# Routing weights moved beside the shared expert's up weights, in a decoder block on eight cores

## The chip, the cores and the metric

The kernel runs on the 8 cores of one Trainium2 chip. Every core works on its own: core 2b + h computes the 128 tokens of half h of sequence b, and there is no exchange between cores. The metric is the device time in microseconds of the slowest core; lower is better.

## The reference

The input is `x` of 4 sequences, 256 tokens, 256 columns, in float32. The program is

```python
x = x + 0.5 * ffn(layernorm(x))     # first layer, L = 0
x = x + gla(layernorm(x))           # cumulative sums of phi(k) * v and phi(k)
x = x + 0.5 * ffn(layernorm(x))     # second layer, L = 1, the same weights
```

and `ffn` is a transformer block with attention of 16 heads of 128 and a mixture of experts. The part that the change touches:

```python
h = rmsnorm(x, ln2_w); t = h.reshape(-1, 256)
logits = t @ gate_w.T                       # gate_w: 16 x 256, one row per expert
probs = softmax(logits); topv, topi = top_k(probs, 6); topv = topv / sum(topv)
hh = silu(t @ eg_w[e].T) * (t @ eu_w[e].T)  # 16 experts, 176 columns each
routed = sum_e topv_e * hh @ ed_w[e].T
shared = silu(t @ sg_w.T) * (t @ su_w.T) @ sd_w.T     # 352 columns
out = x + routed + shared
```

## The kernel before, in words

**Precision.** A float32 operand is kept as a high part, rounded to float32r, and a low part, the remainder. `product` makes a product of three passes over two chunks of 128 rows (high by low, high by high, low by high), so 6 matmuls, each with its own weight load. The tokens `hT` (128 of a tile) are the stationary operand in the mixture of experts, the weights are the moving one, so a matmul there has as many columns as the group of weights is wide.

**Weights.** They come in pieces through 4 raw buffers: SyncE issues the transfer of a piece once the piece four before it is ready; ScalarE (L482) rounds it to its high part, or GpSimd (L419) does so for pieces in `POOL_ROUNDS`; GpSimd subtracts to get the low part (L424, `ring_l` or `kept_l`). The gate, up and down weights of the shared expert (group 0) and of groups 1 to 5 are kept for both layers (`kept_h`, `kept_l`), those of groups 6 to 8 go twice through a ring. The pieces of groups 0 to 2 are loaded during the first layer's attention, between attention pieces: 0g at step 1, 0u at step 3, and all three stages of them (rounding, subtraction) run on GpSimd, in one queue with the attention's.

**Routing weights** (`graw`, 32 columns) have a transfer of their own in ScalarE's queue and two small operations on GpSimd (L446, L448) near the start.

**Mixture of experts.** The first layer computes both tiles of a core (128 past tokens, 128 own ones), the second the own tile alone. A unit is a pair of group and tile. For a unit, TensorE makes `gate` into bank u % 2 and `up` into bank 2 + u % 2; ScalarE takes the tanh of the gate (L567); VectorE's `hidden` first makes (tanh + 1) * gate in two halves (L831), then multiplies with `up` and the routing weight (L838); TensorE transposes the result (L1271); ScalarE copies out the high part (L574, `PT`), VectorE the low part (L846, `PT`); TensorE multiplies with `down`. In the first layer units 0 and 1 are the shared expert on both tiles.

**Order around the change.** Every engine's order is written out by hand. TensorE: gate 0, up 0, the logits of each tile (a product of 16 columns, into bank 7), gate 1, up 1, the transposes of unit 0, gate 2, up 2, and so on. VectorE: `hidden(0)`; `gating(0)`, which takes the maximum of the logits (L860) and subtracts it (L861); in the first layer `hidden(1)`; `gating(1)`, the six greatest; later `gating(2)`, the routing weights (L879). ScalarE: tanh of the first units; the exponentials of the shifted logits (L618), which wait for semaphore `lshift` of `gating(0)`; then the copy of unit 0 and the rounding of the next weight pieces (L482), so all that ScalarE does later stands behind `lshift`. VectorE's `half_residual` (L821, two tensors of 256 columns in SBUF, X and Y) stands behind `hidden(2)` and the low part of unit 1, ahead of `hidden(3)`. The transposes of a unit wait for `hid_ready` and for `ht_ready` of the unit before.

## Time and profile before

| what | value |
| --- | --- |
| median of 3 runs | 269.96 us (269.29 to 271.18) |
| the profiled execution: its own time | 270.64 us |
| its span on the slowest core, core 1 | 268.7 us |
| spans of cores 0 to 7 | 267.0, 268.7, 266.6, 268.1, 266.8, 268.6, 267.5, 264.9 us |
| mean granted TensorE clock, cores 0 to 7 | 0.994, 0.993, 0.999, 0.994, 0.989, 0.989, 0.994, 1.000 |
| TensorE busy | 255.2 us (95%), 1865 matmuls |
| VectorE busy | 198.8 us (74%) |
| ScalarE busy | 158.5 us (59%) |
| GpSimd busy | 171.0 us (64%) |

A span runs from a core's first to its last instruction; the execution's time is 1.94 us longer than the longest span. Busy shares are averages over stages that differ in what holds them up: on core 1 the first layer's attention runs from about 12 to 92 us, its mixture of experts from 93 to 157 us, the linear attention to about 176 us, the second layer's attention to 235 us and its mixture of experts to the end.

### The profile page before, as it was taken

How to read it: one execution, taken by the hardware profiler on the slowest of the kernel's cores; microseconds unless marked ns; L12 is line 12 of the kernel's file. 1: busy time of each engine (PE TensorE's matmuls, PEld its weight loads, DVE VectorE, ACT ScalarE, POOL GpSimd, SP SyncE). 2: the span in 40 equal slices, each digit the busy share in tenths (PEclk: the TensorE clock that was granted, in tenths of full speed). 3: DMA queues.
4: the chain of work that ended last, by engine and by line, in shares of the span. 5: the costliest groups of instructions: out<-in, count | busy, mean ns of one | idle time of the engine just before them, and what ended most of it. 6: DMA issues, size and time to landing. Idle time of an engine off the chain costs nothing.

```text
span 268.7 us, 5605 instructions; the slowest of 8 cores (264.9 to 268.7 us)
## 1 busy us (share of the span) xinstructions
PE 255.2 (95%) x1865; PEld 233.2 (87%) x1865; DVE 198.8 (74%) x702; ACT 158.5 (59%) x405; POOL 171.0 (64%) x144
## 2 busy tenths in 40 slices
PE   8599899999998999999999998989999999999995
PEld 2398899999997699999999975578999999599995
DVE  4468787878787599547578988668888888578553
ACT  1558668687856377657446733136777776265551
POOL 1648798989975059988624835020999996067550
PEclk9799999999999999999999999999999999999999
DMA  6635866656583136666622450001454667125200
GB/s 134 201 87 131 189 130 156 194 161 188 158 215 118 59 80 160 193 164 180 168 78 78 94 147 0 2 2 37 115 154 143 177 154 196 49 63 172 61 0 20
DMA packets 16155, 32.29 MB, mean 120 GB/s; under 512 B 2048, under 2 KB 2816, under 8 KB 16128
## 3 DMA queue, kind: packets, MB, share of 16 engines
q1 hardware_dynamic: 15264, 31.40, 43.6%
q10 hardware_dynamic: 864, 0.54, 0.7%
q8 instruction: 15, 0.25, 0.4%
q14 instruction: 12, 0.10, 0.1%
HBM read 31.80 MB, written 0.13 MB: 119 GB/s over the span
## 4 chain that ended last, share of the span: by engine, by line
PE 47%; DVE 25%; ACT 9%; POOL 8%; DMA 7%; issue 3%; ACTq 0%; DVEq 0%
PE bank L1060 32%; ACT bank L512 5%; DMA raw<-att_dram 5%; POOL ring_l L424 4%; DVE QK L722 3%; PE bank L1100 3%; DVE work L757 3%; PE bank L1271 3%; DMA lnw<-ln_dram 3%; PE bank L1205 3%; DVE bank L740 2%; PE bank L1161 2%; DVE Vl L711 2%; ACT ring_h L482 2%; DVE Cl L775 2%
## 5 line engine op out<-in xcount | busy, mean ns | idle before, releaser
L424 POOL TENSOR_TENSOR ring_l<-raw,ring_h 128x512 fp32r<-128x512 f32 (+1 forms) x82 | 115.0, 1416 | 58.5 <-ACT ring_h L482 56.9
L482 ACT ACTIVATE ring_h<-raw 128x512 fp32r<-128x512 f32 (+1 forms) x67 | 45.2, 691 | 7.5 <-DMA raw<-att_dram 5.3
L1060 PE MATMUL bank<-ring_h,hT 128*128 128x256 f32 (+1 forms) x200 | 35.9, 301 | 0.0
L512 ACT ACTIVATE bank<-bank,nmax 128x256 f32<-128x256 f32 (+1 forms) x48 | 19.7, 410 | 22.3 <-DVE nmax L740 22.3
L831 DVE SCALAR_TENSOR_TENSOR work<-work,bank 128x192 f32<-128x192 f32 (+2 forms) x54 | 15.7, 333 | 20.8 <-ACT work L567 20.7
L424 POOL TENSOR_TENSOR kept_l<-raw,kept_h 128x768 fp32r<-128x768 f32 (+2 forms) x18 | 29.6, 1651 | 1.9 <-ACT kept_h L482 1.2
L1060 PEld LDWEIGHTS bank<-ring_h,hT 128*128 128x128 f32 x200 | 30.2, 189 | 0.0
L1060 PE MATMUL bank<-hT,ring_h 128*128 128x256 f32 x192 | 28.1, 282 | 0.0
L1060 PE MATMUL bank<-kept_h,hT 128*128 128x384 f32 (+2 forms) x144 | 28.0, 316 | 0.0
L1100 PE MATMUL bank<-zeros 128*128 128x512 bf16 x85 | 25.1, 427 | 1.2 <-DVE zeros L964 1.2
L1161 PE MATMUL bank<-QK 128*128 128x128 f32 (+1 forms) x144 | 24.9, 298 | 0.2 <-DVE QK L730 0.2
L1060 PEld LDWEIGHTS bank<-hT,ring_h 128*128 128x128 f32 x192 | 25.1, 190 | 0.0
L1060 PEld LDWEIGHTS bank<-kept_h,hT 128*128 128x128 f32 x144 | 23.4, 189 | 0.0
L1060 PE MATMUL bank<-ring_l,hT 128*128 128x256 f32 (+1 forms) x100 | 22.3, 304 | 0.9 <-DVE Vl L711 0.9
L722 DVE TENSOR_TENSOR QK<-bank,QK 128x512 fp32r<-128x512 f32 (+2 forms) x48 | 20.8, 460 | 2.8 <-ACT QK L503 2.8
L567 ACT ACTIVATE work<-bank,half_rstd 128x384 f32<-128x384 f32 (+2 forms) x27 | 14.9, 550 | 11.3 <-PE bank L1060 10.2
L757 DVE TENSOR_SCALAR work<-bank,rinv 128x256 f32<-128x256 f32 (+1 forms) x48 | 19.6, 437 | 1.1
L574 ACT ACTIVATE PT<-bank 128x384 fp32r<-128x384 f32 (+1 forms) x27 | 12.6, 467 | 12.9 <-PE bank L1271 12.9
L503 ACT ACTIVATE QK<-bank 128x512 fp32r<-128x512 f32 (+1 forms) x32 | 17.4, 545 | 4.6 <-PE bank L1060 4.5
L419 POOL TENSOR_SCALAR ring_h<-raw 128x512 fp32r<-128x512 f32 x15 | 9.3, 623 | 17.0 <-PE bank L1060 11.2
L1060 PE MATMUL bank<-hT,ring_l 128*128 128x256 f32 x96 | 19.6, 286 | 0.0
L740 DVE CUSTOM_DVE_ANT_0 bank<-bank,mask 128x256 f32<-128x256 f32 (+1 forms) x48 | 17.7, 396 | 2.6 <-PE bank L1161 2.4
(167 smaller groups left out, 622.3 us busy)
## 6 DMA issues: line engine op xcount, KB each, us to landing
raw<-att_dram SPq DMA_DIRECT2D x68, 256.0 KB, 3.2
raw<-gu_dram SPq DMA_DIRECT2D x18, 384.0 KB, 3.7
raw<-dn_dram SPq DMA_DIRECT2D x10, 384.0 KB, 4.1
raw<-gu_dram SPq DMA_DIRECT2D x4, 256.0 KB, 4.1
raw<-gu_dram SPq DMA_DIRECT2D x2, 352.0 KB, 3.4
raw<-dn_dram SPq DMA_DIRECT2D x2, 256.0 KB, 3.1
mask<-mask_dram ACTq DMA_DIRECT2D x1, 192.0 KB, 7.4
X<-x_dram ACTq DMA_DIRECT2D x1, 128.0 KB, 3.4
```

The lines of the kernel that those rows point to most:

```text
L424: nc.gpsimd.tensor_tensor(lo, raw_place(n), hi.bitcast(F32), ALU.subtract)\
L482: nc.scalar.activation(place(piece)[0], raw_place(n), ACT.Copy).then_inc(act_rounded, 1)
L503: nc.scalar.activation(QKh[:, 512 * (g % 2):512 * (g % 2) + qkn], qk_bank(g)[:, 0:qkn], ACT.Copy).then_inc(qk_hi, 1)
L512: last = nc.scalar.activation(score_bank(g)[:, a:b], score_bank(g)[:, a:b], ACT.Exp, bias=nmax[:, q:q + 1], scale=-1.0, accum_out=rsum[:, ...
L567: nc.scalar.activation(tanh_t[u % 2][:, 0:width(u)], gate_bank(u), ACT.Tanh, scale=half_rstd[:, t:t + 1])\
L722: return v.tensor_tensor(QKl[:, a + o:a + o + n], qk_bank(g)[:, o:o + n], QKh[:, a + o:a + o + n].bitcast(F32), ALU.subtract)
L740: return v.tensor_tensor_reduce(out=score_bank(g)[:, a:b], in0=score_bank(g)[:, a:b], in1=added[:, a:b], scale=-SCALE, scalar=3.0e38, op0= ...
L757: last = v.tensor_scalar(probs[g % 2][:, a:b], score_bank(g)[:, a:b], rinv[:, q:q + 1], None, ALU.mult)
L831: made = [wrote(v.scalar_tensor_tensor(tanh_t[u % 2][:, o], tanh_t[u % 2][:, o], 1.0, gate_bank(u)[:, o], ALU.add, ALU.mult)) for o in halves]
L1060: last = nc.tensor.matmul(o, a, b, start=start and n == 0, stop=stop and n == len(hi + lo) - 1, skip_group_check=not (start and stop))
L1100: nc.tensor.matmul(idle[:, :], zeros[:, 0:P], zeros[:, :], start=True, stop=True)
L1161: last = nc.tensor.matmul(score_bank(g)[:, a:a + keys], part(qk, P * m, P)[q], part(qk, qn, keys)[k], start=n == 0, stop=q == 1, skip_grou ...
```

## The change

The 16 rows of `gate_w` are laid beside the 352 rows of the shared expert's up weights. The piece 0u is 736 columns wide instead of 704, and the product of up for the shared expert has 368 columns: 352 of up, 16 of logits. The logits of a tile are then read from the bank of its up product. The separate logits products, the transfer, the buffers and the two GpSimd operations of the routing weights go. `gating(0)` waits for the up product of the last query tile (`up_done`) instead of `logits_done`; with the logits of two tiles in two banks, it has one operation per tile where it had one for both. The third unit's up product overwrites the bank that holds the first tile's logits, so it waits for `lshift`. Bank 7 holds no logits any more. Gate 1 of the first layer takes over the wait for the second tile's `hT`.

```diff
-MOE_COLS = [(DC * WIDTHS[g],) * 2 + (len(blocks_at(g)) * D,) for g in range(G)]
+UP_WIDTHS = [WIDTHS[0] + E] + WIDTHS[1:]
+MOE_COLS = [(DC * WIDTHS[g], DC * UP_WIDTHS[g], len(blocks_at(g)) * D) for g in range(G)]
...
-        graw = sb("graw", DC * E)
-        gwh, gwl = sb("gwh", DC * E, F32R), sb("gwl", DC * E, F32R)
...
         def up_bank(u): return bank[2 + u % 2][:, 0:width(u)]
+        def logits(t, L): return bank[2 + QUERY_TILES[L].index(t)][:, WIDTHS[0]:WIDTHS[0] + E]
...
-        logit_bank = bank[7]
...
-                    source = gu_in[2 * piece[2] + piece[3]][:, 0:MOE_COLS[piece[2]][0]]
+                    source = gu_in[2 * piece[2] + piece[3]][:, 0:MOE_COLS[piece[2]][piece[3]]]
...
-            pool.wait_ge(ld_const, 16 * 3)
-            nc.gpsimd.tensor_scalar(gwh[:, :], graw[:, :], 1.0, 1.0, ALU.mult, ALU.mult).then_inc(gw_hi, 1)
-            pool.wait_ge(gw_hi, 1)
-            nc.gpsimd.tensor_tensor(gwl[:, :], graw[:, :], gwh[:, :].bitcast(F32), ALU.subtract)\
-                .then_inc(gw_ready, 1)
+            pool.wait_ge(ld_const, 16 * 2)
...
-            for dst, src in ((graw, gate_in), (mask, mask_in), (sums_raw, sums_in)):
+            for dst, src in ((mask, mask_in), (sums_raw, sums_in)):
                 act.dma_start(dst[:, :], src).then_inc(ld_const, 16)
...
-                logits = logit_bank[:, e].rearrange("p (n e) -> p n e", e=E)
                 if part == 0:
-                    dve.wait_ge(logits_done, TILES * L + n)
-                    link(v.tensor_reduce(mx[:, w], logits, X_AXIS, ALU.max))
-                    v.tensor_tensor(prob3[:, w, 0:E], logits, mx[:, w].unsqueeze(2).broadcast_to([P, n, E]),
-                                    ALU.subtract).then_inc(lshift, 1)
+                    dve.wait_ge(up_done, unit(L, n - 1) + 1)
+                    link([v.tensor_reduce(mx[:, t:t + 1], logits(t, L), X_AXIS, ALU.max) for t in tiles][-1])
+                    for t in tiles:
+                        last = v.tensor_scalar(prob3[:, t, 0:E], logits(t, L), mx[:, t:t + 1], None, ALU.subtract)
+                    last.then_inc(lshift, 1)
                     return
...
-            dve.wait_ge(ld_const, 16 * 3)
+            dve.wait_ge(ld_const, 16 * 2)
...
-            def logits(k, t):
-                rest = wait_hT_high(k, t)
-                product(logit_bank[:, E * t:E * t + E],
-                        [(hT(c, P * t, P), (gwh[:, E * c:E * c + E], gwl[:, E * c:E * c + E]))
-                         for c in range(DC)], rest=rest).then_inc(logits_done, 1)
...
-                rest = wait_hT_high(FFN_NORMS[L], t) if i == 0 else None
+                rest = wait_hT_high(FFN_NORMS[L], t) if i < len(QUERY_TILES[L]) else None
...
                 after(pe, hid_ready, u - 1)
-                product(up_bank(u), [(hT(c, P * t, P), part(w, WIDTHS[g] * c, WIDTHS[g])) for c in range(DC)])\
+                if i == 2:
+                    pe.wait_ge(lshift, L + 1)
+                n = UP_WIDTHS[g]
+                product(bank[2 + u % 2][:, 0:n], [(hT(c, P * t, P), part(w, n * c, n)) for c in range(DC)])\
                     .then_inc(up_done, 1)
...
-                if L == 0:
-                    pe.wait_ge(gw_ready, 1)
                 gate(L, 0)
                 up(L, 0)
-                for t in tiles:
-                    logits(k, t)
...
-    ups = by_group(a["su_w"], a["eu_w"])
+    ups = by_group(np.concatenate([a["su_w"], a["gate_w"]]), a["eu_w"])
...
-        "gate": by_partition(a["gate_w"].T),
```

On TensorE at the start of the first layer's mixture of experts (`gwh`, `gwl` are the routing weights, `kept` the weights of groups 0 and 1, `hT` the tokens, `work` the hidden activations, L1271 the transposes). Before:

```order
L1060 MATMUL bank<-kept_l,hT 128x352 x2
L1060 MATMUL bank<-kept_h,hT 128x352 x4
L1060 MATMUL bank<-kept_l,hT 128x352 x2
L1060 MATMUL bank<-kept_h,hT 128x352 x4
L1060 MATMUL bank<-gwl,hT 128x16 x2
L1060 MATMUL bank<-gwh,hT 128x16 x4
L1060 MATMUL bank<-gwl,hT 128x16 x2
L1060 MATMUL bank<-gwh,hT 128x16 x4
L1060 MATMUL bank<-kept_l,hT 128x352 x2
L1060 MATMUL bank<-kept_h,hT 128x352 x4
L1060 MATMUL bank<-kept_l,hT 128x352 x2
L1060 MATMUL bank<-kept_h,hT 128x352 x4
```

And with the change, where L1263 is the transposes:

```order
L1055 MATMUL bank<-kept_l,hT 128x352 x2
L1055 MATMUL bank<-kept_h,hT 128x352 x4
L1055 MATMUL bank<-kept_l,hT 128x368 x2
L1055 MATMUL bank<-kept_h,hT 128x368 x4
L1055 MATMUL bank<-kept_l,hT 128x352 x2
L1055 MATMUL bank<-kept_h,hT 128x352 x4
L1055 MATMUL bank<-kept_l,hT 128x368 x2
L1055 MATMUL bank<-kept_h,hT 128x368 x4
```

The four rows of 16 columns are gone, and the second half of each pair of 352 is 368 wide; the order of the rest is the same.

On VectorE at the same place: L831 and L838 are `hidden` of units 0 and 1 (`work`), `mx` and `prob` are `gating(0)`. Before:

```order
L831 SCALAR_TENSOR_TENSOR work<-work,bank 128x176 [waits tanh_ready]
L831 SCALAR_TENSOR_TENSOR work<-work,bank 128x176
L838 SCALAR_TENSOR_TENSOR work<-bank,up_scale,work 128x176 [waits dve_step,up_done]
L838 SCALAR_TENSOR_TENSOR work<-bank,up_scale,work 128x176 [waits dve_step]
L860 TENSOR_REDUCE mx<-bank 128x2 [waits logits_done]
L861 TENSOR_TENSOR prob<-bank,mx 128x2x16 [waits dve_step]
L831 SCALAR_TENSOR_TENSOR work<-work,bank 128x176 [waits tanh_ready]
```

And with the change, where L826 and L833 are `hidden`:

```order
L826 SCALAR_TENSOR_TENSOR work<-work,bank 128x176 [waits tanh_ready]
L826 SCALAR_TENSOR_TENSOR work<-work,bank 128x176
L833 SCALAR_TENSOR_TENSOR work<-bank,up_scale,work 128x176 [waits dve_step,up_done]
L833 SCALAR_TENSOR_TENSOR work<-bank,up_scale,work 128x176 [waits dve_step]
L854 TENSOR_REDUCE mx<-bank 128x1 [waits up_done]
L854 TENSOR_REDUCE mx<-bank 128x1
L856 TENSOR_SCALAR prob<-bank,mx 128x16 [waits dve_step]
L856 TENSOR_SCALAR prob<-bank,mx 128x16
L826 SCALAR_TENSOR_TENSOR work<-work,bank 128x176 [waits tanh_ready]
```

Two operations have become four, and they wait for the up product of unit 1, ahead of `hidden` of unit 1. In the second layer, with one query tile, it is two before and two after.

## Rows read from the trace of the kernel before

**Rows 1.** The page: the span, and the chain's shares by engine (section 4).

```profile
span 268.7 us, 5605 instructions; the slowest of 8 cores (264.9 to 268.7 us)
...
PE 47%; DVE 25%; ACT 9%; POOL 8%; DMA 7%; issue 3%; ACTq 0%; DVEq 0%
```

**Rows 2.** Chain of waits, core 1, 30 to 62 us: start us, us, what.

```profile
36.59 1.71 POOL kept_l L424
```

**Rows 3.** Timeline of POOL, 35 to 43 us: start us, us, engine line op tile.

```profile
35.73 0.78 POOL L419 TENSOR_SCALAR kept_h<-raw 128x704 fp32r<-128x704 f32 x1
36.59 1.71 POOL L424 TENSOR_TENSOR kept_l<-raw,kept_h 128x704 fp32r<-128x704 f32 x1
...
40.77 0.83 POOL L419 TENSOR_SCALAR kept_h<-raw 128x768 fp32r<-128x768 f32 x1
41.69 1.84 POOL L424 TENSOR_TENSOR kept_l<-raw,kept_h 128x768 fp32r<-128x768 f32 x1
```

**Rows 4.** Timeline of PE, 90 to 108 us, first layer: start us, us, instruction.

```profile
95.43 0.28 PE L1060 MATMUL bank<-gwl,hT 128*128 128x16 f32 x2
...
96.69 0.57 PE L1060 MATMUL bank<-kept_l,hT 128*128 128x352 f32 x2
...
97.74 0.48 PE L1060 MATMUL bank<-kept_l,hT 128*128 128x352 f32 x2
...
98.71 0.49 PE L1271 MATMUL bank<-ident,work 128*128 128x128 f32 x3
...
100.08 0.51 PE L1060 MATMUL bank<-kept_l,hT 128*128 128x384 f32 x2
...
101.12 0.49 PE L1271 MATMUL bank<-ident,work 128*128 128x128 f32 x3
```

**Rows 5.** Timeline of DVE, 90 to 110 us, the same place.

```profile
97.41 0.70 DVE L838 SCALAR_TENSOR_TENSOR work<-bank,up_scale,work 128x176 f32<-128x176 f32 x2
98.03 0.18 DVE L860 TENSOR_REDUCE mx<-bank 128x2 f32<-128x32 f32 x1
98.25 0.19 DVE L861 TENSOR_TENSOR prob<-bank,mx 128x32 f32<-128x32 f32 x1
...
100.34 0.56 DVE L846 TENSOR_TENSOR PT<-bank,PT 128x384 fp32r<-128x384 f32 x1
...
101.11 0.49 DVE L879 TENSOR_SCALAR cw<-bank,rs,up_scale 128x16 f32<-128x16 f32 x2
```

**Rows 6.** Timeline of ACT, 90 to 110 us, the same place.

```profile
98.47 0.51 ACT L618 ACTIVATE prob<-prob,rstd 128x16 f32<-128x16 f32 x2
99.23 0.49 ACT L574 ACTIVATE PT<-bank 128x384 fp32r<-128x384 f32 x1 [0.25 <-PE bank L1271]
99.62 1.57 ACT L482 ACTIVATE ring_h<-raw 128x768 fp32r<-128x768 f32 x2
```

**Rows 7.** Timeline of POOL, 104.25 to 106.2 us.

```profile
104.14 2.04 POOL L424 TENSOR_TENSOR ring_l<-raw,ring_h 128x768 fp32r<-128x768 f32 x1
```

**Rows 8.** Chain of waits, core 1, 97 to 125 us: start us, us, what.

```profile
103.63 2.84 DVE X L821 x2
...
108.50 0.52 PE bank L1271 x3
```

**Rows 9.** Timeline of PE, 232 to 248 us, second layer.

```profile
237.62 0.28 PE L1060 MATMUL bank<-gwl,hT 128*128 128x16 f32 x2
...
238.21 0.60 PE L1060 MATMUL bank<-kept_l,hT 128*128 128x384 f32 x2
...
243.91 0.49 PE L1271 MATMUL bank<-ident,work 128*128 128x128 f32 x3
```

**Rows 10.** Timeline of DVE, 232 to 248 us.

```profile
242.53 0.86 DVE L838 SCALAR_TENSOR_TENSOR work<-bank,cw,work 128x176 f32<-128x176 f32 x3
```

**Rows 11.** Timeline of ACT, 232 to 248 us.

```profile
241.32 0.58 ACT L567 ACTIVATE work<-bank,half_rstd 128x384 f32<-128x384 f32 x1
```

**Rows 12.** Chain of waits, core 1, 0 to 62 us, at the program's start.

```profile
1.63 7.05 DMA lnw<-ln_dram
```

More of the change, by code:

```diff
@@ L153, with program @@
 ROLL_ORDER = [(g, part) for g in ROLLED for part in range(3)]
-def program(nc, x_in, att_in, gu_in, dn_in, gate_in, ln_in, ident_in, mask_in, sums_in, out):
+def program(nc, x_in, att_in, gu_in, dn_in, ln_in, ident_in, mask_in, sums_in, out):
     ctx = ExitStack()
@@ L276, in program @@
         weight_ready = sem("weight_ready")
-        gw_hi, gw_ready, sums_ready = sem("gw_hi"), sem("gw_ready"), sem("sums_ready")
+        sums_ready = sem("sums_ready")
         dve_step = sem("dve_step")
@@ L289, in program @@
         wo_done, y_ready, ss_ready = sem("wo_done"), sem("y_ready"), sem("ss_ready")
-        logits_done, lshift, lexp, rms_scaled = sem("logits_done"), sem("lshift"), sem("lexp"), sem("rms_scaled")
+        lshift, lexp, rms_scaled = sem("lshift"), sem("lexp"), sem("rms_scaled")
         gate_done, up_done, tanh_ready, hid_ready = (
@@ L1469 @@
     nc = bacc.Bacc("TRN2", target_bir_lowering=False, num_devices=CORES)
-    names = ("x", "att", "gu", "dn", "gate", "ln", "ident", "mask", "sums")
+    names = ("x", "att", "gu", "dn", "ln", "ident", "mask", "sums")
     args = [nc.dram_tensor(n + "_dram", maps[0][n + "_dram"].shape, F32, kind="ExternalInput").ap()
```

## The prediction

> **What bounds the kernel now.** I read the page first for the shares, then the chain of waits in order of time to see which engine ends last in which stage, then the timelines of the engines at the three places that the change touches. TensorE is busy nearly all the time, yet only 47% of the chain is TensorE's; VectorE has 25%, ScalarE, GpSimd and the transfers the rest [rows 1]. So a microsecond taken from TensorE is worth a microsecond only in stages where TensorE itself ends last. Three places matter. In the first layer's attention the chain runs through GpSimd's low parts, and the shared expert's up piece is one of its links: its subtraction stands in the chain [rows 2]. At the start of the first layer's mixture of experts TensorE works without a gap, but the chain leaves it for ScalarE's rounding of two weight pieces and then VectorE's residual, which holds it for 2.84 us; TensorE takes over again only at 108.50 [rows 8]. In the second layer the same stage is TensorE's almost to the end.
>
> **First layer's attention: the wider piece.** The piece 0u goes from 704 to 736 columns, half way to the 768 of other pieces. GpSimd rounds 704 columns in 0.78 us and 768 in 0.83, subtracts 704 in 1.71 and 768 in 1.84 [rows 3]. Half of the differences is 0.025 + 0.065 = 0.09 us, and since this piece is on the chain I count it in full: **+0.09**. The bounds are 0, if a later wait has room for it, and 0.18, if the transfer, 4.5% larger as well, costs as much again. The second layer keeps this piece, so it is paid once.
>
> **The program's start.** One transfer of ScalarE's queue and two GpSimd operations on 32 columns go. The transfer stood behind lnw in its queue, and it is lnw that the chain waits for, 7.05 us from its issue [rows 12]; what comes behind it should not change its landing. The two small operations stood in a pause of GpSimd before its next piece was rounded by ScalarE. I count 0 for both, covered by the landing of lnw and by ScalarE's rounding; if that cover were gone they would be worth some tenths.
>
> **First layer, TensorE.** The 12 narrow matmuls take from 95.43 to 96.69, so 1.26 us [rows 4]. Against them stand 16 more columns in two up products. An up product of 352 columns takes 98.71 - 97.74 = 0.97 us, one of 384 takes 101.12 - 100.08 = 1.04 [rows 4]; half of the difference is 0.035 each. TensorE's work shrinks by 1.26 - 0.07 = 1.19 us, and the transposes of unit 0 could start at 98.71 - 1.19 = 97.52.
>
> They can't: they need `hidden(0)`, which VectorE ends at 97.41 + 0.70 = 98.11 [rows 5], and that is set by the norm and the tanh ahead of it, which the change leaves alone. So about 0.6 us of the 1.19 is at once a wait of TensorE. What happens to the rest depends on two other queues.
>
> VectorE: the new wait of `gating(0)` for the second up product ends at 97.52, before VectorE gets there at 98.03, so it costs nothing, and `hidden(1)` behind it isn't held up by it. But gating(0) has four operations instead of two. The old pair takes 0.18 and 0.19 [rows 5]; two subtractions of 16 columns in the same form of instruction take 0.49 together at L879 [rows 5]. Each extra one costs between nothing (pipelined) and its full time, 0.18 + 0.25 = 0.43; I take 0.2 for both, since neither depends on its neighbour. `lshift` then comes at about 98.64 instead of 98.44.
>
> ScalarE: it starts the exponentials at 98.67 and ends them at 99.18 (0.51 for two [rows 6]). Behind them stands the copy of unit 0's high part, which began at 99.23, when the transposes were done [rows 6]. So ScalarE's wait changes from the transposes to the exponentials, and the copy starts when it did, 99.2. The bounds: -0.25, if lshift isn't later at all (exponentials end at 98.98), and +0.2, if the extra operations cost 0.43. Everything after that on ScalarE keeps its time, and first of all the rounding of two pieces from 99.62 [rows 6], on which GpSimd waits. GpSimd then subtracts three pieces in a row; the last of them is busy from 104.14 for 2.04 us, to 106.18 [rows 7]. 
>
> TensorE meanwhile doesn't run ahead: the transposes of unit 1 also need the low part of unit 0, which VectorE makes at 100.34 for 0.56 us [rows 5], with the extra operations until 101.1. Before, they started at 101.12 [rows 4]. So TensorE is back in its old time after one unit. For the first layer I count **0**, between -0.25 and +0.2: the 1.19 us turn into a wait for hidden(0) and one for the low part of unit 0.
>
> **Second layer.** Six narrow matmuls go, 237.62 to 238.21, 0.59 us, and one up product gets 0.035 longer [rows 9]: 0.555 us. There is one query tile, so gating(0) keeps two operations. TensorE would reach the transposes of unit 1 at 243.91 - 0.555 = 243.36 [rows 9]. They need `hidden(1)`, which ends at 242.53 + 0.86 = 243.39 [rows 10], and some 0.1 us for the semaphore. This unit can't be earlier, as its tanh starts at 241.32 [rows 11], directly behind ScalarE's copy and rounding, which hang on `lshift` and so on VectorE. So the transposes start at 243.5, and of the 0.555 there stays **-0.4**. From there to the end TensorE ends last, so this is carried through. Bounds: 0 and -0.555.
>
> **The narrow product's price.** The row has 0.59 us for six matmuls of 16 columns, 98 ns apiece [rows 9], because each brings its own weight load. The Trainium skill, TensorE: Matmul & The Clock Gate, section "Wait — 56ns, not 53.3ns?", says that matmuls never start less than about 25 ns apart however few their columns. By that floor, as an estimate, the six would be 0.15 us and their loss worth 0.12 after the added columns; the trace has four times that, so the row is used.
>
> **Sum.** 0.09 + 0 - 0.4 = -0.31 us. The profiled execution has 270.64 us, 0.68 above the median of 269.96, so it would go to 270.33, and the median to 269.65.
>
> **The rivals.**
>
> *A, the first layer keeps its saving too.* TensorE is busy without a gap there on core 1, and if the copy and the rounding moved up with it, the time would fall by 1.19 + 0.555 - 0.09 = 1.66 us: 268.3. For it: TensorE gets to 108.50 with a short wait only, so both engines are near the bound. Against it: the chain of norm, tanh, hidden(0), gating(0) and exponentials has no TensorE in it. Chance 0.12.
>
> *B, slower: the residual loses a second round against GpSimd.* L821 is two instructions. The first gets through at the boundary between two GpSimd subtractions, at 104.14, because it is already waiting from 103.63 [rows 7, 8]; the second waits for the next subtraction. If VectorE came more than 104.14 - 103.63 = 0.51 us later relative to GpSimd, the first would wait until 106.18 and the second for one subtraction more, 1.84 us [rows 3]. That gives 269.65 + 1.84 = 271.5. Against it: the extra operations cost at most 0.43 and VectorE has a short pause before hidden(2). Chance 0.07. The Trainium skill, SBUF — State Buffer, section "Who interferes with whom", says that a VectorE instruction with two SBUF inputs and a GpSimd one that reads SBUF exclude each other, and that whichever is issued second is blocked to the other's end. The end of L821 in [rows 7, 8] agrees.
>
> *C, nothing comes of it in the second layer either.* TensorE waits at the transposes of unit 0 or 1 for all that it saved, if VectorE's new subtraction or ScalarE behind it is slower by some tenths; then only the wider piece is left: 269.96 + 0.09 = 270.05. Chance 0.18.
>
> *D, the start moves.* The landing of lnw is 7.05 us long and has nothing to do after it but wait [rows 12]; with one transfer fewer in the same queue it may land earlier, and the spans of the eight cores, 264.9 to 268.7 [rows 1], show that what happens in the transfers is worth microseconds. I take up to 1 us: 268.6. Chance 0.1.
>
> That the change doesn't do what it says is excluded by the order of instructions, which shows 18 matmuls fewer and the wide products.
>
> **Forecast.** 269.7 us, chance 0.53 with its own range of 269.2 to 270.2. The range for 8 in 10 takes in C, most of D and the bounds of the terms, and the spread of the three runs shown: **268.5 to 270.9**. A change of 1%, 2.7 us, is about what a measurement can tell from none. No case reaches it: A is 0.6% faster, B 0.6% slower. So faster by over 1% has 0.03, within 1% 0.94, slower 0.03.
>
> **What would show it.** The first layer: a wait of TensorE of about 0.6 us before the transposes of unit 0 and one before those of unit 1; the copy of unit 0's high part released by the exponentials at the same distance from the first gate product as now; L821 still near 2.8 us, ending 0.3 us after GpSimd's instruction. The second layer: TensorE's transposes of unit 1 0.4 us nearer to the first gate product, with a short wait for VectorE. The 736-column piece at 0.80 and 1.78 us on GpSimd. I am wrong if the copy comes earlier than the exponentials allow, if L821 gets shorter or longer by a whole subtraction, or if the second layer's transposes wait longer than 0.15 us.

## The result: 0.5% faster, where 0.1% was forecast

| what | before | changed |
| --- | --- | --- |
| median time, 22 runs each | 270.16 us | 269.02 us |
| ratio of the times | 1 | 0.9947, 95% interval 0.9930 to 0.9964 |
| longest span in the profiled execution | 268.7 us | 267.4 us |
| TensorE | 1865 matmuls, 255.2 us | 1847 matmuls, 253.3 us |
| VectorE | 702 instructions, 198.8 us | 704 instructions, 199.2 us |
| GpSimd | 144 instructions, 171.0 us | 142 instructions, 170.9 us |

The ratio leaves out the disturbed runs (some of either kernel near 293 us), the medians don't. The time lies in the range given, and the change is within 1%, but the gain is 1.4 us by the ratio (0.53% of 270), 1.1 by the medians, and not 0.31. The changed kernel was timed twice more, on other chips beside other kernels: 0.9966 (0.9944 to 0.9989) and 0.9964 (0.9939 to 0.9989). The mean of the three is 0.9959, a gain of 1.1 us. It is that number that has to be explained.

The page of the changed kernel, answering to [rows 1]: the span, and the first line of its section 1.

```profile
span 267.4 us, 5569 instructions; the slowest of 8 cores (264.1 to 267.4 us)
...
PE 253.3 (95%) x1847; PEld 230.7 (86%) x1847; DVE 199.2 (74%) x704; ACT 157.9 (59%) x405; POOL 170.9 (64%) x142
```

**Distances instead of clock times.** The eight cores of one profile reach the same instruction up to 4 us apart, so two cores' clock times can't be compared. I cut each core's timeline at four instructions that every kernel has: T, the first transposes of Z (the start); Y1 and Y2, the first transposes of Y, which end the attention of the first and the second layer; U3, the transposes of unit 3 in the first layer's experts (108.50 in [rows 8]). The table gives the mean over the cores for T and Y1, and medians over the cores for the three distances behind them, in us:

| kernel | T | Y1 | Y1 to U3 | U3 to Y2 | Y2 to the end |
| --- | --- | --- | --- | --- | --- |
| before | 8.88 | 90.14 | 16.68 | 125.82 | 34.34 |
| changed | 8.52 | 89.52 | 16.53 | 125.50 | 33.95 |
| changed, second profile | 8.63 | 89.24 | 16.54 | 125.89 | 33.95 |
| changed, third profile | 8.54 | 89.11 | 16.53 | 125.68 | 33.97 |

Y1 to U3 and Y2 to the end repeat to 0.02 us from profile to profile. U3 to Y2 varies by core: its shortest value is 125.44 before and 125.40, 125.39 and 125.43 in the three profiles of the changed kernel, so the work there has its old length. I read what is above it as waits for pieces of weights and stretches at a lower granted clock; the clock is shown for one case: in the profile before, cores 4 and 5 have 127 us there, and core 5 has a granted clock of 0.81 from 104 to 116 us. Y1 varies by core too, by up to 3.8 us in one of these profiles. Part of that is TensorE's granted clock just after the start. Two cores of the kernel before, 8 to 12 us, core 1 and then core 7 (busy times of TensorE, its weight loads, VectorE, ScalarE and GpSimd, then the granted clock, the transfers' share and GB/s):

```profile
8.00:12.00 4.00, 2.46 (x8) 1.32 (x9) 1.02 (x4) 2.95 (x9) 2.06 (x4) 0.64 0.72 243
...
8.00:12.00 4.00, 2.88 (x17) 1.92 (x18) 1.70 (x10) 3.37 (x9) 2.58 (x3) 1.00 0.67 209
```

On core 1 the clock is 0.50 from 10 to 12 us, the lower of its two levels (1.2 GHz of 2.4). TensorE had stood idle before T on both, 2.72 us on core 1 and 3.00 on core 7; what decides which core's clock falls isn't shown. Core 1 has Y1 at 91.84, core 7 at 88.37. In the profile before, four cores (0, 1, 3 and 6) have such a stretch at 0.59 to 0.70, in the first profile of the changed kernel one (core 0). The other cores have a mean Y1 of 89.17 before and of 89.29 in the changed kernel, so the 0.62 us between the two kernels' Y1 in the table don't show an earlier start or a shorter attention.

**First layer.** Timeline of TensorE, changed kernel, core 0 (its Y1 is at 91.12), answering to [rows 4]: start, length, instruction, and in brackets the idle time before it and what ended it.

```profile
95.74 0.50 PE L1055 MATMUL bank<-kept_l,hT 128*128 128x368 f32 x2
...
97.46 0.55 PE L1263 MATMUL bank<-ident,work 128*128 128x128 f32 x3 [0.54 <-DVE work L833]
...
100.41 0.52 PE L1263 MATMUL bank<-ident,work 128*128 128x128 f32 x3 [0.29 <-DVE PT L841]
...
103.93 0.49 PE L1263 MATMUL bank<-ident,work 128*128 128x128 f32 x3
...
107.66 0.52 PE L1263 MATMUL bank<-ident,work 128*128 128x128 f32 x3
```

The narrow products are gone, and both forecast waits are there: 0.54 us for `hidden(0)` and 0.29 for VectorE's low part of unit 0. VectorE at the same place, answering to [rows 5]:

```profile
96.70 0.70 DVE L833 SCALAR_TENSOR_TENSOR work<-bank,up_scale,work 128x176 f32<-128x176 f32 x2
97.32 0.25 DVE L854 TENSOR_REDUCE mx<-bank 128x1 f32<-128x16 f32 x2
97.60 0.38 DVE L856 TENSOR_SCALAR prob<-bank,mx 128x16 f32<-128x16 f32 x2
97.89 0.57 DVE L826 SCALAR_TENSOR_TENSOR work<-work,bank 128x176 f32<-128x176 f32 x2
...
99.70 0.56 DVE L841 TENSOR_TENSOR PT<-bank,PT 128x384 fp32r<-128x384 f32 x1
...
102.77 2.85 DVE L816 SCALAR_TENSOR_TENSOR X<-Y,X 128x256 f32<-128x256 f32 x2
```

The two extra operations cost VectorE's own queue 0.07 us together: the next instruction begins 0.57 us after the first reduction (97.32 to 97.89) where it was 0.50 (98.03 to 98.53, the latter from the same timeline as [rows 5]). For `lshift` they cost more, as it comes only with the end of the last one: ScalarE's exponentials start 0.69 us after the first reduction (98.01) and started 0.44 after it (98.47 in [rows 6]), 0.25 us later. The new wait for the second up product costs nothing, as its last matmuls begin at 96.08. The residual takes 2.85 us, as it did [rows 8]. ScalarE, answering to [rows 6]:

```profile
98.01 0.51 ACT L613 ACTIVATE prob<-prob,rstd 128x16 f32<-128x16 f32 x2 [1.40 <-DVE prob L856]
98.43 0.47 ACT L569 ACTIVATE PT<-bank 128x384 fp32r<-128x384 f32 x1
98.80 1.57 ACT L477 ACTIVATE ring_h<-raw 128x768 fp32r<-128x768 f32 x2
```

The copy of unit 0 begins at 98.43, behind the exponentials, with no wait for the transposes; counted from Y1 it is at 7.31 us, where it was 99.23 - 91.84 = 7.39 on core 1 before. The exponentials hold ScalarE for 0.42 us (98.01 to 98.43), and not for their 0.51. So ScalarE gained 0.08 us.

**The wider piece** on GpSimd, answering to [rows 3]:

```profile
35.57 0.81 POOL L418 TENSOR_SCALAR kept_h<-raw 128x736 fp32r<-128x736 f32 x1
36.47 1.79 POOL L423 TENSOR_TENSOR kept_l<-raw,kept_h 128x736 fp32r<-128x736 f32 x1
```

**Second layer**, TensorE, answering to [rows 9], on core 0, whose Y2 is at 233.18; the transposes of unit 0 and of unit 1:

```profile
238.63 0.49 PE L1263 MATMUL bank<-ident,work 128*128 128x128 f32 x3
...
242.29 0.55 PE L1263 MATMUL bank<-ident,work 128*128 128x128 f32 x3
```

Counted from Y2 they stand at 5.45 and 9.11 us, where they stood at 6.07 and 9.57. The 0.62 us at unit 0 are cut to 0.46 at unit 1, since there the transposes wait for `hidden(1)`, whose tanh starts at its old distance from Y2 (240.16, so 6.98 us), where ScalarE's order lets it; 0.39 reach the end.

### The profile page after: what moved, and what is told of

Same layout as the page of the kernel before. It is cut to its first block, busy times and chain, and to the rows that moved or that the text cites. A ratio compares the mean times of both kernels' runs of the same rounds, so it can differ in the third digit from the quotient of the medians.

```text
span 267.4 us, 5569 instructions; the slowest of 8 cores (264.1 to 267.4 us)
## 1 busy us (share of the span) xinstructions
PE 253.3 (95%) x1847; PEld 230.7 (86%) x1847; DVE 199.2 (74%) x704; ACT 157.9 (59%) x405; POOL 170.9 (64%) x142
## 4 chain that ended last, share of the span: by engine, by line
PE 48%; DVE 25%; ACT 9%; DMA 7%; POOL 7%; issue 3%; ACTq 0%; DVEq 0%
PE bank L1055 32%; ACT bank L507 4%; POOL ring_l L423 4%; PE bank L1200 3%; DMA raw<-att_dram 3%; DVE QK L717 3%; DVE work L752 3%; PE bank L1156 3%; DVE bank L735 2%; PE bank L1263 2%; DMA lnw<-ln_dram 2%; PE bank L1095 2%; DVE Vl L706 2%; DMA raw<-dn_dram 2%; DVE Cl L770 2%
## 5 line engine op out<-in xcount | busy, mean ns | idle before, releaser
L826 DVE SCALAR_TENSOR_TENSOR work<-work,bank 128x192 f32<-128x192 f32 (+2 forms) x54 | 15.7, 332 | 20.7 <-ACT work L562 20.6
L423 POOL TENSOR_TENSOR kept_l<-raw,kept_h 128x768 fp32r<-128x768 f32 (+3 forms) x18 | 29.7, 1663 | 0.8
L1055 PE MATMUL bank<-kept_h,hT 128*128 128x384 f32 (+3 forms) x144 | 28.2, 317 | 0.0
L1156 PEld LDWEIGHTS bank<-QK 128*128 128x128 f32 x144 | 19.1, 190 | 0.6 <-DVE QK L725 0.4
```

Of the source, the lines that this page charges most:

```text
L423: nc.gpsimd.tensor_tensor(lo, raw_place(n), hi.bitcast(F32), ALU.subtract)\
L826: made = [wrote(v.scalar_tensor_tensor(tanh_t[u % 2][:, o], tanh_t[u % 2][:, o], 1.0, gate_bank(u)[:, o], ALU.add, ALU.mult)) for o in halves]
L1055: last = nc.tensor.matmul(o, a, b, start=start and n == 0, stop=stop and n == len(hi + lo) - 1, skip_group_check=not (start and stop))
L1156: last = nc.tensor.matmul(score_bank(g)[:, a:a + keys], part(qk, P * m, P)[q], part(qk, qn, keys)[k], start=n == 0, stop=q == 1, skip_grou ...
```

## The experiments

All times are ratios to the kernel before, run in turn on the same chip, with 95% intervals. The distances are those of the table above.

| kernel | ratio | T | Y1 | Y1 to U3 | U3 to Y2 | Y2 to the end |
| --- | --- | --- | --- | --- | --- | --- |
| changed, transfer back | 0.9990 (0.9962 to 1.0018) | 8.48 | 89.75 | 16.54 | 125.50 | 33.96 |
| the same, again | 0.9965 (0.9939 to 0.9990) | 8.78 | 90.11 | 16.54 | 125.59 | 33.94 |
| data half alone | 1.0010 (0.9986 to 1.0033) | 8.53 | 89.84 | 16.70 | 125.62 | 34.38 |
| the same, again | 0.9998 (0.9973 to 1.0022) | 8.76 | 89.92 | 16.70 | 125.47 | 34.34 |
| before, wide piece | 1.0004 (0.9982 to 1.0026) | 8.51 | 90.03 | 16.68 | 125.62 | 34.29 |
| narrow products back, first layer | 1.0023 (0.9990 to 1.0057) | 8.71 | 89.79 | 17.53 | 125.66 | 33.98 |
| narrow products back, second layer | 0.9970 (0.9944 to 0.9996) | 8.46 | 89.24 | 16.54 | 125.77 | 34.38 |
| rounding early | 1.0011 (0.9983 to 1.0038) | 8.80 | 89.53 | 17.30 | 125.44 | 33.94 |
| one residual | 0.9954 (0.9928 to 0.9981) | 8.28 | 89.58 | 15.79 | 126.20 | 33.96 |
| lnw first | 1.0024 (0.9998 to 1.0050) | 9.77 | 91.55 | 16.54 | 125.79 | 33.98 |

### The second layer's products put back

```diff
@@ in the changed kernel, start of the experts, after up(L, 0)
+                if L == 1:
+                    w0 = place(("moe", 0, 0, 1))
+                    for t in tiles:
+                        product(bank[7][:, E * t:E * t + E],
+                                [(hT(c, P * t, P), part(w0, UP_WIDTHS[0] * c + WIDTHS[0], E)) for c in range(DC)],
+                                rest=wait_hT_high(k, t))
```

> The changed kernel with the 6 narrow matmuls of the second layer put back; their results are not used. My theory: the stretch from the second layer's first transposes of Y to the end goes from 33.95 us to 34.35 us, as in the kernel before, and the time rises by 0.4 us, to 0.9965 of before. Rival C: nothing of the saving was real, and both stay.

The stretch went from 33.95 to 34.38 us, as in the kernel before (34.34). The saving of 0.4 us is this one, and it comes from the six matmuls. The ratio can't tell 0.4 us, 0.15%, from its neighbours; the distance can.

### The first layer's products put back

The same edit with `if L == 0`.

> The changed kernel with the 12 narrow matmuls of the first layer put back on TensorE between unit 0 and unit 1; their results are not used. My theory: TensorE has a pause of that length there, so the transposes of unit 3 move by under 0.15 us against the changed kernel (16.54 us after the first transposes of Y) and the time stays within 0.1 us of the changed kernel. Rival A: the first layer keeps the saving, so the transposes of unit 3 come 1.2 us later and the time is 0.45% over the changed kernel, about 0.999 of before.

U3 came 1.0 us later, which is what rival A foretold and not what I did. But it is also 0.85 us later than in the kernel before, which has the same twelve matmuls. VectorE on core 0 (Y1 at 90.12) tells why:

```profile
95.70 0.71 DVE L833 SCALAR_TENSOR_TENSOR work<-bank,up_scale,work 128x176 f32<-128x176 f32 x2
97.31 0.26 DVE L854 TENSOR_REDUCE mx<-bank 128x1 f32<-128x16 f32 x2 [0.90 <-PE bank L1055]
```

VectorE stood 0.90 us idle for TensorE ahead of `gating(0)`. In the kernel before it waited for the logits; in the changed one it waits for the second up product, which comes behind gate 1. The added products and what follows them push the last matmuls of that product back by 1.36 us (counted from Y1 they begin at 6.32 us, on core 0 of the changed kernel at 4.96), and `gating(0)` comes 0.99 us later. So this run did not measure the saving of the matmuls; it measured the new wait once its cover is gone. By the difference of the two, the wait is free in the changed kernel by some 0.4 us of slack, and it has that slack only because the twelve matmuls are gone. Rival A isn't borne out by it: the changed kernel itself has only 0.15 us between Y1 and U3.

### One rounding ahead of the exponentials

```diff
@@ in the changed kernel, ScalarE
+                early = 1 if L == 0 else 0
+                round_weights("moe", L, early, slice(0, 1))
                 act.wait_ge(lshift, L + 1)
...
-                    round_weights("moe", L, i)
+                    round_weights("moe", L, i, slice(1 if i == early else 0, None))
```

> The changed kernel, with one rounding of a weight piece on ScalarE (the piece 6d) moved ahead of the wait for the shifted logits, in both layers. ScalarE is idle there for 1.4 us, a rounding takes 0.84. My theory (the first layer's saving is held back by ScalarE's rounding and GpSimd's subtractions behind it, which lock VectorE's residual out): GpSimd's three subtractions start 1 us or more earlier, the residual ends earlier, and the transposes of unit 3 come 0.5 to 0.9 us sooner than 16.54 us after the transposes of Y; in the second layer unit 1's tanh comes 0.5 us sooner and the end 0.1 to 0.2 us. Sum: 0.6 to 1.1 us less than the changed kernel, 0.991 to 0.9925 of before. Rival: the first layer is held by VectorE's own work and not by GpSimd's, then the transposes of unit 3 stay within 0.15 us, and the time is that of the changed kernel.

GpSimd did start sooner, and the stretch got longer by 0.76 us. Timelines of VectorE, and of GpSimd cut to a window to show single instructions, core 0:

```profile
99.68 0.55 DVE L843 TENSOR_TENSOR PT<-bank,PT 128x384 fp32r<-128x384 f32 x1
100.15 3.61 DVE L818 SCALAR_TENSOR_TENSOR X<-Y,X 128x256 f32<-128x256 f32 x2
```

```profile
99.64 1.84 POOL L423 TENSOR_TENSOR ring_l<-raw,ring_h 128x768 fp32r<-128x768 f32 x1 [0.69 <-ACT ring_h L477]
101.43 2.04 POOL L423 TENSOR_TENSOR kept_l<-raw,kept_h 128x768 fp32r<-128x768 f32 x1
```

The residual's two instructions take 3.61 us instead of 2.85. The first arrives at 100.15, in the middle of a subtraction that ends at 101.48; the second finds the next one, to 103.47, ahead of it, and ends at 103.76. Its end follows GpSimd's instruction by 0.29 us, as it did before [rows 7, 8], while the wait grew because the train now lies so that VectorE arrives early in one of its instructions. This is the mechanism of rival B, at another phase. In the second layer unit 1's tanh came 0.6 us sooner (6.37 us after Y2, for 6.98) and nothing came of it: the transposes of unit 1 stay at 9.10. On VectorE its `hidden` stands behind the routing weights and the low part of unit 0.

### One residual, and gating(1) behind the low part of unit 0

```diff
@@ in the changed kernel, VectorE
-                for t in QUERY_TILES[L]:
-                    last = v.scalar_tensor_tensor(cols(X, t), cols(Y, t), 0.5, cols(X, t), ALU.mult, ALU.add)
-                link(last)
+                a = slice(D * QUERY_TILES[L][0], TILES * D)
+                link(v.scalar_tensor_tensor(X[:, a], Y[:, a], 0.5, X[:, a], ALU.mult, ALU.add))
...
                     if i == first:
+                        if first > 1:
+                            gating(L, 1)
                         gating(L, 2)
```

> The changed kernel with two edits on VectorE in the first layer's mixture of experts: the half residual of both tiles is one instruction of 512 columns instead of two of 256, and gating(1) stands behind the low part of unit 0 instead of ahead of it. My theory: the residual then waits for one GpSimd subtraction instead of two and ends about 1.3 us sooner, the low part of unit 0 comes 0.6 us sooner, TensorE loses its wait of 0.29 us before the transposes of unit 1 and the 0.09 before those of unit 3, which come at 16.2 instead of 16.54 us. Time 0.3 to 0.4 us less than the changed kernel, 0.9935 of before. Rival: the residual is long for another reason than GpSimd's instruction (its operands, the bank it stands behind), then one instruction of 512 columns takes as long as the two, 2.8 us, and unit 3's transposes gain nothing from it.

It did more than expected where it was meant to, and next to nothing for the time. VectorE, TensorE and ScalarE on core 2 (Y1 at 90.56):

```profile
98.43 0.55 DVE L840 TENSOR_TENSOR PT<-bank,PT 128x384 fp32r<-128x384 f32 x1
...
102.20 1.13 DVE L816 SCALAR_TENSOR_TENSOR X<-Y,X 128x512 f32<-128x512 f32 x1
```

```profile
99.38 0.49 PE L1265 MATMUL bank<-ident,work 128*128 128x128 f32 x3
...
106.34 0.49 PE L1265 MATMUL bank<-ident,work 128*128 128x128 f32 x3
...
111.45 0.52 PE L1265 MATMUL bank<-ident,work 128*128 128x128 f32 x3 [1.43 <-DVE PT L840]
```

```profile
108.09 0.85 ACT L477 ACTIVATE kept_h<-raw 128x768 fp32r<-128x768 f32 x1 [3.11 <-DMA raw<-dn_dram]
```

One instruction over the 512 columns takes 1.13 us where two over 256 took 2.85: it is locked out once and not twice. It ends at 103.33, so 0.59 us into GpSimd's next subtraction, which in turn takes 2.31 us where the one ahead of it takes 1.84:

```profile
102.74 2.31 POOL L423 TENSOR_TENSOR ring_l<-raw,ring_h 128x768 fp32r<-128x768 f32 x1
```

Unit 1's transposes lose their wait, and U3 comes at 15.79 us, 0.75 sooner. But from U3 to Y2 it then takes 126.20 us and no core has under 125.94, where all the other kernels have cores at 125.4. The rows say why: ScalarE waits 3.11 us for the transfer of a piece of down weights, and TensorE 1.43 us for a unit that hangs on it. On core 2 of the changed kernel's second profile, whose Y1 is 0.28 us later, ScalarE starts on that piece at the same time, after a shorter wait:

```profile
107.97 0.85 ACT L477 ACTIVATE kept_h<-raw 128x768 fp32r<-128x768 f32 x1 [2.59 <-DMA raw<-dn_dram]
```

Y1 to Y2 is 141.99 us in the sum of these medians, against 142.03, 142.43 and 142.21 in the three profiles of the changed kernel; by the shortest values of U3 to Y2 the gain is 0.2 us. So at this point the first layer's experts are held by the arrival of their weights, and most of the 0.75 us won at their head is returned there. I expect the same for rival A: had the first layer kept its 1.19 us up to U3, it would have met this wait.

### The transfer put back

```diff
@@ in the changed kernel, ScalarE's queue (and the count of 3 instead of 2 in the waits for ld_const)
-            for dst, src in ((mask, mask_in), (sums_raw, sums_in)):
+            for dst, src in ((graw, gate_in), (mask, mask_in), (sums_raw, sums_in)):
```

> The changed kernel, with the transfer of the routing weights put back in its old place of ScalarE's queue (loaded, read by nobody); nothing else. My theory: the transfer stood behind the one that the start waits for, so the start (the first transposes of Z) lies where it does without it, at a mean of about 8.5 us over the cores, and the time stays at 0.995 of before, like the changed kernel. Rival D: the removed transfer is what moved the start; then the first transposes are at about 8.9 us as in the kernel before, and the time goes up by some 0.4 us, to about 0.996 to 0.997 of before.

The start didn't move (8.48 us, and 8.78 in the second run below). The ratio, 0.9990, was nearer to the kernel before than to the changed one, and its interval allowed both. So it was run again, beside the other two:

> The changed kernel with the transfer of the routing weights put back, the second time, beside the data half and the changed kernel on one chip. The products' half of the change alone. By stages it should be 0.998 of before (0.13 and 0.40 us shorter, as the changed kernel). Theory: it is level with the changed kernel beside it within 0.1%, the transfer is worth nothing. Rival D: it is 0.2% or more behind the changed kernel again, as the first time (0.999 against 0.9947 and 0.9966 on other chips), and the mean of the first transposes of Y is 0.4 us later.

> The changed kernel, the third time. Theory: 0.995 to 0.998 of before; the fixed stages say 0.998, the first two comparisons 0.9947 and 0.9966. If it is 0.9975 or more, what the stages show is all there is; if it is under 0.996, something of 0.5 us or more outside these two stages belongs to the change.

0.9965 and 0.9964: level, on one chip. The theory holds there. Y1, though, is at 90.11 with the transfer and at 89.11 in the changed kernel beside it; the part on what stays open comes back to that.

### The data half and the wide piece alone

The data half is the kernel before, with the routing weights in piece 0u, without their transfer and their GpSimd operations, and with its narrow products reading `kept` (`w0` is the place of piece 0u):

```diff
-                        [(hT(c, P * t, P), (gwh[:, E * c:E * c + E], gwl[:, E * c:E * c + E]))
+                        [(hT(c, P * t, P), part(w0, UP_WIDTHS[0] * c + WIDTHS[0], E))
```

> The data half of the change alone: the routing weights come with piece 0u, their own transfer and GpSimd operations are gone, but the logits are still products of 16 columns of their own, and VectorE's gating is that of before. My theory: the stages from the first transposes of Y on are those of before (unit 3's transposes 16.67 us after them, 34.34 us from the second layer's to the end) and the time is 1.000 of before. Rival D: the transfers' half is what made the rest of the measured gain, 0.3% of the 0.53%; then this kernel is at 0.997, and its first transposes of Y come 0.6 us sooner on average than in the kernel before (90.15 us).

> The data half alone, the second time. Theory: 1.000 of before within 0.15%, as in the first run (1.001). Rival D: under 0.998.

1.0010 and 0.9998. All distances behind Y1 are those of before. The half that moves data is worth nothing that can be measured; the gain needs the half that merges the products. The wide piece alone, in the kernel before:

```diff
+UP_WIDTHS = [WIDTHS[0] + E] + WIDTHS[1:]
+MOE_COLS = [(DC * WIDTHS[g], DC * UP_WIDTHS[g], len(blocks_at(g)) * D) for g in range(G)]
...
-                product(up_bank(u), [(hT(c, P * t, P), part(w, WIDTHS[g] * c, WIDTHS[g])) for c in range(DC)])\
+                product(up_bank(u), [(hT(c, P * t, P), part(w, UP_WIDTHS[g] * c, WIDTHS[g])) for c in range(DC)])\
```

> The kernel before, with the piece 0u 736 columns wide (the last 32, the routing weights, are loaded and split and read by nobody); its own transfer of the routing weights and all products stay. My theory: GpSimd's two instructions on it take 0.80 and 1.78 us, the attention of the first layer gets longer by about 0.1 us and the time is that of before within noise (0.999 to 1.001). Rival: the wider piece changes more than its own length, since it shifts the whole train of transfers; then the mean over the cores of the first transposes of Y leaves 89.5 to 90.2 us, up or down.

1.0004, with GpSimd's instructions at the forecast lengths and Y1 at 90.03. The 0.09 us can be seen in the instructions only.

### lnw first in its queue

```diff
@@ in the changed kernel, ScalarE
-            act.dma_start(cols(X, 1), x_in[:, 1, :]).then_inc(ld_x[1], 16)
-            for dst, src in ((ident, ident_in), (lnw, ln_in)):
-                act.dma_start(dst[:, :], src).then_inc(ld_first, 16)
+            act.dma_start(lnw[:, :], ln_in).then_inc(ld_first, 16)
+            act.dma_start(cols(X, 1), x_in[:, 1, :]).then_inc(ld_x[1], 16)
+            act.dma_start(ident[:, :], ident_in).then_inc(ld_first, 16)
```

> The changed kernel with lnw (2 KB) moved to the front of ScalarE's queue of transfers, ahead of X's second tile and the identity. The start waits for lnw. Theory: the first transposes of Z come 0.5 to 1 us sooner than 8.5 us on average, but the first layer's attention, which waits for weight pieces, gives at least half of it back, so the first transposes of Y come 0 to 0.5 us sooner and the time changes by under 0.2%. Rival: the start is on the path in full, then the first transposes of Y and the time both gain what the start gains.

It went the other way. Chain of waits at the start, core 2; below it the page's list of transfers in the first 20 us on the slowest core (size, median time from issue to landing):

```profile
1.16 5.72 DMA X<-x_dram
```

```profile
X<-x_dram ACTq DMA_DIRECT2D x1, 128.0 KB, 5.4
...
ident<-ident_dram ACTq DMA_DIRECT2D x1, 64.0 KB, 6.9
lnw<-ln_dram ACTq DMA_DIRECT2D x1, 2.0 KB, 3.3
```

lnw lands after 3.3 us instead of the 7.05 of [rows 12], but X's second tile, behind it, lands 5.4 us after its issue (3.3 on the same core in the third profile of the changed kernel), and now the start waits for that: T is 1.2 us later. Y1 is 2.3 us later than in the mean of the three profiles of the changed kernel (91.55 against 89.29), and the ratio is 0.65% above theirs, 1.8 us. So a late start is not given back by the attention. That Y1 loses more than T has a second cause beside it: seven of the eight cores have a stretch at a lower granted clock between 8 and 16 us, after TensorE had stood idle for X, where the three profiles of the changed kernel have one, two and one such core. Over all profiles the cores with such a stretch take 81.7 us from T to Y1 and the others 80.9. The run doesn't separate the two costs on one core.

## Why the prediction was right or wrong

**The wider piece, +0.09.** Its size was right: 0.81 and 1.79 us on GpSimd, for 0.78 and 1.71. That it would show in the time was not: the kernel with that piece alone has 1.0004, with an interval of 0.9982 to 1.0026, so up to 0.2% either way isn't excluded.

**The start, 0.** T is 8.88, 8.51, 8.48 and 8.78 us in the four profiles with the transfer, and 8.28 to 8.80 in the nine without it (lnw first left aside), so no effect of the transfer on it can be seen. That fits the reason given, that it stood behind lnw.

**TensorE in the first layer, -1.19 turned to 0.** Measured -0.15. The two waits that were to swallow the saving are there, 0.54 and 0.29 us. `lshift` was forecast 0.2 us later and came 0.25 later; the exponentials were taken at 0.51 us and hold ScalarE for 0.42, so its copy came 0.08 us sooner and not in its old place. Naming GpSimd's lock on the residual as what holds U3 was at most a part of it: one experiment shortened the residual and took the wait at unit 1 away together, and moved U3 by 0.75 us, where the residual alone had become 1.72 us shorter. What each of its two edits did isn't separated. The lock, and that its end follows GpSimd's instruction by 0.3 us, was shown twice, at 2.85 and at 3.61 us. The Trainium skill, SBUF — State Buffer, section "Who interferes with whom", says that the second to issue is fully blocked; the trace agrees, and one instruction in place of two, 1.13 us for 2.85, is the use of it.

**The second layer, -0.4.** Measured -0.39, and +0.43 back with the six matmuls. The waits are where they were forecast. The row's price per narrow matmul was the right one: at unit 0 the six and their wider up product are worth 0.62 us, where the floor of 25 ns of the Trainium skill (TensorE: Matmul & The Clock Gate, "Wait — 56ns, not 53.3ns?") would have left 0.12. The trace doesn't agree with taking that floor for matmuls that bring their own weight load.

**The sum, -0.31, was too small.** The time has 1.1 us by three comparisons, 1.4 by the first alone. The stages that the change edits give 0.15 + 0.39 = 0.54. Against that the terms have 0 for the first layer (missed by 0.15) and +0.09 for the wider piece, which didn't show. One thing had no term at all: the time that an execution takes beyond its longest span. It is 1.90 to 1.97 us, in the mean of the executions, for the kernel before, the wide piece and the data half, and 1.79 to 1.81 for the changed kernel and its other variants, the one with the transfer back among them. That is 0.1 us more. It goes with the merged product and not with the moved data; its cause is open.

**Does the first stage hold the rest?** By the profiles it might: the four with the transfer have a mean Y1 of 90.01, the nine without 89.53 (two of the data half, three of the changed kernel, four of its variants; lnw first left aside). But a mean over eight cores that differ by 3 to 4 us is uncertain by some 0.4 us, and the clock after the start, shown above, is in it. The spans of all eight cores are known for every timed execution, not for the profiled ones alone, and they decide more. Mean span over the cores, over the same executions as the ratios, against the kernel before beside it, with 95% intervals, in us:

| kernel | mean span | against before |
| --- | --- | --- |
| changed, second comparison | 265.71 | -0.65 ± 0.2 |
| changed, third comparison | 265.85 | -0.68 ± 0.3 |
| transfer back | 266.10 | -0.40 ± 0.25 |
| the same, again | 265.76 | -0.77 ± 0.2 |
| data half alone | 266.36 | 0.00 ± 0.2 |
| the same, again | 266.35 | -0.18 ± 0.2 |
| before, wide piece | 266.37 | +0.01 ± 0.25 |

The changed kernel's cores gain 0.65 to 0.68 us on average, and the stages explain 0.54 of that; the difference is within the interval. The data half, which has no transfer either, would have to gain the same half microsecond of Y1, and has nothing that can be told from 0. With the transfer put back the mean of the two gains is 0.58. So the first stage does not hold half a microsecond.

**What stays open.** In the second and third comparison the mean times differ by 0.89 and 0.84 us: 0.54 from the two stages, 0.1 from what lies outside the spans, and the rest, some 0.2, from the remainder of the mean span and from the slowest core, which is 1.97 to 1.99 us above the mean core before and 1.85 and 1.92 in the changed kernel. Nothing shows that this rest is more than noise. The first comparison has 1.4 us, and for its half of the kernel before no spans are known, so it can't be taken apart.

**The rivals.** A: refuted by the 0.15 us; its experiment was confounded and answered another question. B: didn't happen in the changed kernel, but its mechanism was seen when a subtraction train was shifted. C: refuted by 33.95 us. D: not borne out. Neither T nor the mean span shows an effect of the transfer, though a tenth or two isn't excluded.

## What to carry to other kernels

A narrow product that needs its own weight loads costs as much as its loads do, some 100 ns for each matmul here (from 95.45 to 96.65 us on core 1 of the kernel before, where the twelve matmuls of 16 columns run, weight loads are busy for 1.20 of the 1.20 us); put its columns beside a wider product with the same stationary operand, and pay some 6 to 8 ns for each (16 more columns, by the forecast's rows and by 1.01 us for six matmuls of 368 against 0.96 for 352 in the changed kernel). Before counting the saving, follow what the next wait of that engine hangs on: of 1.19 + 0.555 us, 0.54 came through, and most of the rest went to waits for VectorE. When VectorE adds two SBUF tensors beside a GpSimd train, make it one instruction. To judge changes of a few tenths of a microsecond, measure distances between fixed instructions on all cores; two of them repeat to 0.02 us where the time has 0.25%. For stages that vary by core, take the mean of all cores' spans over all executions, known here to 0.1 us, and not eight cores of one profile.

## What the runs showed of the hardware

With a 2 KB transfer at the head of ScalarE's queue, the 128 KB transfer behind it landed 3.6 to 5.7 us after its issue on the eight cores, where it had landed after 2.5 to 3.6 us in the three profiles of the changed kernel. The kernel with that order is 1.8 us slower than the changed one.

Single cores can run at a lower granted clock for tens of microseconds. Core 4 in the profile with the early rounding, by stretches: busy times of TensorE, its weight loads, VectorE, ScalarE and GpSimd, then the granted clock, the transfers' share and GB/s:

```profile
230.00:240.00 10.00, 9.85 (x58) 8.50 (x57) 7.39 (x31) 6.24 (x13) 6.16 (x4) 0.99 0.24 74
240.00:250.00 10.00, 10.00 (x65) 9.82 (x64) 6.64 (x22) 4.80 (x8) 3.62 (x3) 0.81 0.44 126
250.00:260.00 10.00, 10.00 (x68) 9.96 (x68) 4.99 (x16) 4.37 (x8) 6.58 (x4) 0.81 0.00 0
```

TensorE was busy all the time before and during the fall from 0.99 to 0.81, and the last stage took 36.5 us on this core and 33.9 on six of the others. Such a fall in the middle of the program is in 3 of the 14 profiles (before: cores 4 and 5; early rounding: cores 4 and 5; wide piece: core 1) and in none of the three of the changed kernel. The shorter one after the start is in 13 of them, on one to four cores, and on seven with lnw first. Since the metric is the slowest core, both are among what a comparison of a few tenths has to be made against.
